# Routing weights spread over partitions by transfers through HBM instead of products on TensorE

### What does this kernel compute?

```python
xn = layernorm(x)
# branch 1: a recurrence over the 512 steps of a batch, 64 states
A = -softplus(A_log); Delta = softplus(xn @ Wd.T + bd)          # one Delta per row
dA = exp(A * Delta);  dB = (dA - 1) / (A + 1e-6) * (xn @ WB.T + bB)
Ct = shifted_cumprod(dA); s = cumsum(dB / (Ct + 1e-6))
Y = (Ct * Ct * s) @ Wo.T + bo
# branch 2: 16 experts, 4 chosen for each row, inner size 64, and a shared expert
scores = sigmoid(xn @ gate_w.T); idx = top4(scores + gate_b)
comb = scores at idx, divided by their sum, times 2.5           # 16 weights per row
for e in range(16):
    y += comb[:, e] * (silu(xn @ gate_e.T) * (xn @ up_e.T)) @ w2_e.T
y += (silu(xn @ gate_s.T) * (xn @ up_s.T)) @ w2_s.T
out = x + Y + y
```

### What does the change do?

The transposed weights and delta (32 rows, `rows_t`) are stored to a scratch array in HBM, one store for each tile. Loads with a broadcast source bring the two rows of a pair back over 64 partitions each, two pairs to a load, into four buffers `cb`; delta comes back over the 64 partitions of a state half. `cast` and `delta` leave TensorE's list, and the selector array and the split of the weights into high and low parts go. In the first two tiles the product is weighted as before, from `cb`; in the last two (`direct`) VectorE first multiplies the up product with its weights in PSUM and then with silu. One ring bank goes over to the up products, which have three. All engines have new orders, and SyncE has one of its own. The negated mean is made once, and the normalization adds it.

```diff
-DELTA = EXPERTS + 1
-ROW = EXPERTS + 3
-KSEL = 72
+DELTA = EXPERTS
+ROW = 72
+ROWS = 32
-ROUTE_STEPS = 13
-SILU_BUFS = 3
-V_BUFS = 18
+ROUTE_STEPS = 11
+SILU_BUFS = 4
+V_BUFS = 16
+EARLY = 2
+CB_BUFS = 4
...
-warm0 turn0 turn1 warm1 open0 open1 up0 gate1 gate2 turn2 gate3 up1 proj0 proj1 gate4 up2 logits0 up3 gate5
-up4 gate6 turn3 turn4 up5 up6 proj2 proj3 gate7 gate8 logits1 up7 gate9 up9 gate10 up10 spread0 spread1 gate11
-cast0 up11 gate12 cast1 gate13 up12 cast2 gate14 delta0 gate15 up13 up14 cast3 cast4 gate16 down0 cast5 gate17
-up15 down1 up16 cast6 gate18 up18 down2 gate19 up19 gate20 down3 cast7 spread2 gate21 up20 spread3 cast9 down4
-gate22 delta1 up21 down5 gate23 gate24 cast10 up22 down6 up23 down7 cast11 gate25 cast12 gate26 down8 cast13
-up24 cast14 down9 down10 down11 up25 cast15 gate27 cast16 up27 cast18 down12 gate28 down13 cast19 down14
-gate29 cast20 cast21 down15 down16 gate30 up28 cast22 down17 down18 up29 gate31 cast23 up30 cast25 down19
-gate32 up31 cast26 down20 down21 down22 gate33 gate34 cast27 up32 down23 cast28 down24 cast29 down25 cast30
-down26 up33 gate35 cast31 down27 cast32 up34 down28 cast34 down29 cast35 down30 down31 down32 down33 down34
-down35"""
+warm0 turn0 turn1 warm1 open0 open1 gate1 up0 turn2 proj0 gate2 gate3 proj1 up1 turn3 logits0 up2 gate4 gate5
+up3 proj2 up4 gate6 up5 gate7 gate8 turn4 spread0 up6 spread1 gate9 up7 proj3 up9 gate10 gate11 gate12 up10
+up11 up12 gate13 down0 down1 gate14 logits1 down2 up13 gate15 down3 up14 down4 gate16 gate17 down5 up15 gate18
+up16 up18 down6 gate19 up19 down7 gate20 spread2 gate21 spread3 down8 down9 down10 down11 gate22 down12 up20
+gate23 down13 down14 up21 down15 up22 down16 gate24 gate25 up23 gate26 down17 down18 up24 down19 gate27 up25
+down20 up27 down21 down22 gate28 down23 gate29 gate30 up28 gate31 up29 gate32 up30 down24 down25 up31 down26
+gate33 gate34 up32 up33 down27 up34 gate35 down28 down29 down30 down31 down32 down33 down34 down35"""
 ACT_ORDER = """
-table0 acalc0 table1 wh1 norm1 wh0 xh0 xh1 wh4 wh2 wh3 silu0 wh6 wh7 wh8 silu1 xh2 wh5 silu2 wh11 bs0 silu3
-lt1 wh10 silu4 wh9 table2 sig0 table3 xh3 xh4 silu5 silu6 bs2 lt2 lt3 silu7 silu8 bs3 table4 sig1 table5 silu9
-routedt0 silu10 routedt1 wh12 silu11 high0 silu12 high1 silu13 silu14 table6 decay0 table7 silu15 high3 silu16
-silu17 high4 square0 silu18 route24 high5 silu19 routedt2 high6 high7 silu20 silu21 routedt3 silu22 table8
-decay1 table9 high8 high9 silu23 high10 silu24 high11 square1 high12 high13 silu25 silu26 high14 silu27 high15
-high16 high17 high18 silu28 high19 silu29 high20 high21 silu30 high22 silu31 silu32 high23 high25 silu33
-silu34 high26 high27 high28 high29 high30 high31 silu35 high32 high34 high35"""
+table0 acalc0 table1 wh1 xh0 wh0 norm1 xh1 wh2 wh3 wh4 wh9 wh7 silu0 wh5 silu1 xh2 lt0 bs0 wh6 wh8 bs1 lt1
+silu2 xh3 silu3 table2 sig0 table3 silu4 silu5 silu6 lt2 bs2 wh11 silu7 routedt0 xh4 routedt1 wh12 silu8 silu9
+wh10 bs3 silu10 silu11 lt3 high0 high1 table4 decay0 table5 silu12 high2 high3 high4 silu13 table6 sig1 table7
+high5 silu14 silu15 high6 high7 square0 silu16 silu17 silu18 silu19 high8 high9 high10 routedt2 silu20 high11
+routedt3 high12 high13 silu21 high14 high15 high16 table8 decay1 table9 high17 silu22 silu23 high18 high19
+silu24 high20 high21 silu25 silu26 high22 square1 high23 silu27 silu28 silu29 silu30 high24 high25 high26
+silu31 high27 high28 silu32 high29 silu33 silu34 high30 high31 silu35 high33 high34 high35"""
 DVE_ORDER = """
-stats0 aggr0 mom0 stats1 aggr1 adve0 mom1 adve1 adve2 adve3 shift1 norm0 adve4 stats2 aggr2 xl0 mom2 adve5 xl1
-wl2 wl4 norm2 adve6 wl3 adve7 stats3 xl2 adve8 aggr3 mom3 adve9 v0 stats4 lt0 v1 aggr4 mom4 zprep0 v2 v3 bs1
-v4 route0 soft0 wl9 route1 soft1 xl3 xl4 soft2 route3 v5 v6 route4 route5 soft3 zprep1 route6 route7 v7 v8
-route8 soft4 route9 soft5 route10 route11 route12 route13 soft6 route14 soft7 v9 soft8 wl10 v10 h0 soft9 v11
-h1 route16 h2 v12 route17 route18 high2 route19 v13 h3 v14 cumprod0 route21 h4 h5 route22 v15 route23 soft10
-soft11 v16 v17 db0 v18 h6 wl11 route25 rec1 rec3 h7 rec2 rec0 v19 h9 low7 cumsum0 v20 v21 cumprod1 h10 v22
-tail1 low10 h11 v23 cteps1 h12 h13 v24 rec6 h14 h15 v25 v26 db1 h16 out0 h18 h19 rec5 rec7 h20 low18 rec4 v27
-h21 v28 v29 h22 h23 cumsum1 h25 v30 tail2 h26 out1 v31 high24 tail3 h27 low26 low25 h28 h29 v32 h30 v33 out2
-h31 h32 v34 v35 low32 high33 h34 h35 low34 low35 out3"""
+stats0 aggr0 mom0 stats1 aggr1 adve0 mom1 norm0 adve1 adve2 adve3 shift1 adve4 stats2 aggr2 adve5 mom2 wl1
+adve6 xl0 xl1 wl3 wl4 norm2 adve7 wl2 stats3 adve8 aggr3 adve9 mom3 xl2 stats4 norm3 aggr4 v0 mom4 wl6 zprep0
+xl3 v1 v2 route0 soft0 route1 v3 route3 soft1 route4 soft2 route5 soft3 route6 soft4 route7 soft5 route8
+route9 route10 v4 v5 wl11 xl4 v6 v7 v8 v9 h0 h1 h2 low0 low1 h3 h4 cumprod0 db0 cteps0 v10 rec2 zprep1 rec0
+v11 rec1 soft6 route11 h5 h6 soft7 h7 v12 rec3 route12 v13 v14 route14 v15 route15 soft8 v16 route16 h9
+route17 soft9 v17 soft10 cumsum0 route19 tail0 soft11 route20 h10 route21 h11 low9 low10 low8 h12 h13 low11
+low12 h14 low13 h15 h16 v18 v19 out0 h18 tail1 h19 v20 cumprod1 h20 v21 v22 rec4 v23 h21 rec6 h22 v24 h23 rec5
+v25 v26 rec7 db1 h25 h26 cumsum1 v27 v28 h27 tail3 low24 low25 h28 v29 out1 v30 h29 h30 v31 h31 v32 v33 h32
+v34 h34 high32 v35 h35 low33 low34 low35 out2 out3"""
 POOL_ORDER = """
-rstd0 rstd1 wl1 wl0 rstd2 wl6 wl7 wl5 rstd3 norm3 rstd4 norm4 wl8 route2 pick0 route15 low0 low1 low2 route20
-low3 cteps0 low5 low4 wl12 low6 z0 tail0 low8 low9 low11 low12 low13 low14 low15 low16 low17 low19 low20 z1
-low21 low22 low23 low24 low27 low28 low29 low30 low31 low33"""
+rstd0 rstd1 wl0 rstd2 wl5 wl7 rstd3 wl8 rstd4 norm4 route2 wl9 wl12 wl10 low2 low3 low4 low5 low6 route13 z0
+low7 route18 low14 low15 low16 cteps1 low17 low18 low19 low20 low21 low22 low23 z1 tail2 low26 low27 low28
+low29 low30 low31 low32"""
+SP_ORDER = """
+store0 store1 load0 load1 delta0 load2 load3 load4 load5 load6 store2 load7 store3 load8 delta1 load9 load10
+load11 out0 load12 load13 load14 load15 out1 out2 out3 out4"""
...
-        ring_ps = [bank("ring0"), bank("ring1")]
+        ring_ps = bank("ring")
         gate_ps = [bank("gate0"), bank("gate1")]
-        up_ps = [bank("up0"), bank("up1")]
+        up_ps = [bank("up0"), bank("up1"), bank("up2")]
...
+        def direct(n):
+
+            return n // STEPS >= EARLY and n % STEPS < PAIRS
+
+        def wait_h(eng, i):
+
+            n = DOWNS.index(divmod(i, PAIRS))
+            if has(POOL_ORDER, "h", n):
+                eng.wait_ge(h_pool, count(POOL_ORDER, "h", n))
+            else:
+                eng.wait_ge(h_dve, count(DVE_ORDER, "h", n))
+
+        def weighted(eng, n):
+
+            b, e = DOWNS[n]
+            i, m = b * PAIRS + e, b * STEPS + e
+            eng.wait_ge(v_done, m + 1)
+            if i >= H_BUFS:
+                wait_low(eng, DOWNS.index(divmod(i - H_BUFS, PAIRS)))
+            if direct(m):
+                eng.wait_ge(silu_done, m + 1)
+                return eng.tensor_tensor(h[:, i % H_BUFS, :], silu[:, m % SILU_BUFS, :], up_ps[i % 3][:], ALU.mult)
+            return eng.tensor_tensor(h[:, i % H_BUFS, :], v[:, i, :], weight_rows(eng, i), ALU.mult)
+
+        def wait_product(eng, n):
+
+            if direct(n):
+                wait_h(eng, n // STEPS * PAIRS + n % STEPS)
+            else:
+                eng.wait_ge(v_done, n + 1)
+
+        def weight_rows(eng, i):
+
+            c = i // 2
+            eng.wait_ge(cb_in[c % CB_BUFS], 32 * (c // CB_BUFS + 1))
+            return cb[:, c % CB_BUFS, i % 2, :]
...
+            for what, n in items(SP_ORDER):
+                if what == "store":
+
+                    sp.wait_ge(routed_t_done[n], 1)
+                    sp.dma_start(scratch[n], rows_t[:, cols(n)]).then_inc(stored[n], 16)
+                if what == "delta":
+
+                    for half in range(2):
+                        b = 2 * n + half
+                        sp.wait_ge(stored[b], 16)
+                        sp.dma_start(delta_b[attn_half(b), n, :],
+                                     scratch[b, DELTA:DELTA + 1, :].to_broadcast([STATES, TILE])).then_inc(
+                                         delta_in[n], 16)
+                if what == "load":
+
+                    b, j = divmod(n, PAIRS // 2)
+                    sp.wait_ge(stored[b], 16)
+                    if n >= CB_BUFS:
+                        free = 2 * (n - CB_BUFS) + 1
+                        if free // PAIRS < EARLY:
+                            wait_h(sp, free - 1)
+                            wait_h(sp, free)
+                        else:
+                            sp.wait_ge(v_done, free // PAIRS * STEPS + free % PAIRS + 1)
+                    pairs = scratch[b, 4 * j:4 * j + 4, :].rearrange("(q e) t -> e q t", e=2)
+                    for e, half in enumerate((slice(0, INTER), slice(INTER, P))):
+                        sp.dma_start(cb[half, n % CB_BUFS, :, :],
```

(159 more changed lines are left out.)

13 lines of the change are left out of this document (3 added, 10 removed).

### What did one profiled run look like?

One profiled execution on the slowest core, in us unless ns is written; L12 is line 12 of the kernel. 1 busy time (PEld: TensorE's weight loads), 2 busy tenths in 40 slices (PEclk: granted clock), 3 DMA queues, 4 the chain that ended last, 5 costly groups with the idle time before them and its releaser, 6 DMA issues.

```text
span 109.8 us, 1680 instructions
## 1 busy us (share of the span) xinstructions
PE 99.5 (91%) x458; PEld 74.7 (68%) x458; DVE 95.6 (87%) x251; ACT 70.2 (64%) x123; POOL 64.3 (59%) x67
## 2 busy tenths in 40 slices
PE   6969998919999999999889998997999999999980
PEld 2325786718766887788667884884788788689870
DVE  0389999986998999999999999969998998989860
ACT  4197787947999889964388954770754456446310
POOL 7076559999001085627653673864779976499400
PEclk9999999999999999999999999999999999999999
DMA  2899910000000000000000000000200002002002
GB/s 61 238 362 417 362 69 3 0 0 6 0 0 3 0 0 0 3 6 0 0 0 0 0 0 0 3 0 0 96 6 0 0 0 96 3 0 96 9 0 96
DMA packets 2458, 5.30 MB, mean 48 GB/s; under 512 B 400, under 2 KB 1040, under 8 KB 2320
## 3 DMA queue, kind: packets, MB, share of 16 engines
q1 hardware_dynamic: 2160, 5.11, 12.8%
q10 hardware_dynamic: 288, 0.08, 0.3%
HBM read 4.14 MB, written 1.05 MB: 47 GB/s over the span
## 4 chain that ended last, share of the span: by engine, by line
PE 46%; DVE 19%; POOL 10%; issue 10%; ACT 7%; DMA 3%; POOLq 1%; DVEq 0%; ACTq 0%
PE ring L869 6%; POOL hl L389 5%; PE y L839 5%; PE y L844 5%; PE y L840 5%; PE gate L839 4%; PE gate L844 4%; PE gate L840 4%; PE up L844 4%; PE up L839 4%; PE up L840 4%; DMA xr<-x_rows 3%; DVE stats L610 3%; DVE v L802 3%; ACT L520 2%
## 5 line engine op out<-in xcount | busy, mean ns | idle before, releaser
L389 POOL TENSOR_TENSOR hl<-h,hh 128x512 fp32r<-128x512 f32 x24 | 32.9, 1379 | 18.8 <-ACT hh L599 14.3
L599 ACT ACTIVATE hh<-h 128x512 fp32r<-128x512 f32 x31 | 19.4, 629 | 18.0 <-DVE h L816 14.0
L816 DVE TENSOR_TENSOR h<-v,ring 128x512 f32<-128x512 f32 x32 | 21.0, 674 | 1.6 <-PE ring L869 1.4
L802 DVE TENSOR_TENSOR v<-silu,up 128x512 f32<-128x512 f32 x32 | 21.3, 674 | 1.1 <-issue 0.8
L591 ACT ACTIVATE silu<-gate 128x512 f32<-128x512 f32 x32 | 18.7, 591 | 5.5 <-PE gate L844 4.8
L839 PE MATMUL gate<-xh,wh 128*128 128x512 f32 (+1 forms) x37 | 14.8, 400 | 0.5 <-ACT silu L591 0.3
L844 PE MATMUL gate<-xl,wh 128*128 128x512 f32 (+1 forms) x37 | 14.6, 394 | 0.0
L840 PE MATMUL gate<-xh,wl 128*128 128x512 f32 (+1 forms) x37 | 14.3, 387 | 0.0
L869 PE MATMUL ring<-routed_t,pick 72*128 72x512 f32 x32 | 13.1, 414 | 1.3 <-DVE h L816 1.2
L520 ACT ACT_TABLE_LOAD x10 | 12.8, 1283 | 1.8 <-PEq L1011 1.6
L839 PE MATMUL y<-hh,wh 128*128 128x512 f32 (+1 forms) x36 | 13.3, 370 | 0.2 <-POOL hl L389 0.2
(11 more groups left out here) (122 smaller groups left out, 186.7 us busy)
## 6 DMA issues: line engine op xcount, KB each, us to landing
w<-weights SPq DMA_DIRECT2D x2, 512.0 KB, 6.3
xt<-x_cols SPq DMA_DIRECT2D x1, 1024.0 KB, 10.4
xr<-x_rows SPq DMA_DIRECT2D x3, 256.0 KB, 7.8
out<-xt SPq DMA_DIRECT2D x3, 256.0 KB, 2.4
w<-weights SPq DMA_DIRECT2D x1, 640.0 KB, 7.8
xr<-x_rows SPq DMA_DIRECT2D x2, 128.0 KB, 3.8
w<-weights SPq DMA_DIRECT2D x1, 256.0 KB, 4.3
out<-xt SPq DMA_DIRECT2D x2, 128.0 KB, 1.9
```

What stands on the lines that cost most here:

```text
L389: return eng.tensor_tensor(hl[:, n % SPLIT_BUFS, :], hidden(n), hh[:, n % SPLIT_BUFS, :].bitcast(F32), ALU.subtract)
L599: act.activation(hh[:, n % SPLIT_BUFS, :], hidden(n), ACT.Copy).then_inc(high_act, 1)
L802: dve.tensor_tensor(v[:, i % V_BUFS, :], silu[:, n % SILU_BUFS, :], up_ps[i % 2][:], ALU.mult).then_inc(v_done, 1)
L816: dve.tensor_tensor(h[:, i % H_BUFS, :], v[:, i % V_BUFS, :], ring("cast", n)[:], ALU.mult).then_inc(h_done, 1)
```

### How fast was the old version?

| | |
|---|---|
| median of three runs | 112.68 us |
| profiled execution, its time | 111.59 us |
| its span | 109.8 us |
| TensorE (PE) busy | 99.5 us (91%), 458 matmuls |
| VectorE (DVE) busy | 95.6 us (87%) |
| ScalarE (ACT) busy | 70.2 us (64%) |
| GpSimd (POOL) busy | 64.3 us (59%) |
| granted TensorE clock | full in all 40 slices |
| moved by DMA | 5.30 MB |

### What was expected?

TensorE and VectorE were both full where the change acts, and VectorE was not relieved: 97.6 us busy + 9 idle at the ends + 2.5 in the middle = 109 span, plus 1.8 = 110.8 us, 8 in 10 between 107.3 and 114.6.

### Faster or slower?

Change in run time: +3.2%.

| | before | after |
|---|---|---|
| median | 112.14 us (4 runs) | 115.59 us (4 runs, 114.76 to 116.53) |
| ratio | | 1.032, 95% interval 1.017 to 1.046 |
| profiled execution: time, span | 111.59, 109.8 us | 116.53, 114.7 us |
| PE busy | 99.5 us, 458 matmuls | 97.3 us, 422 matmuls |
| DVE busy | 95.56 us | 95.56 us |

The change makes the kernel slower, by 1.7 to 4.6%.

The account below looks back on a forecast made before the run.

Parts of the forecast that it names:

- the transfers have room: Loads of weights: 512 KB perhaps 3 to 5 us each, sixteen over some 70 us, four buffers deep; no wait added.
- The operations in between: In both halves, about ten VectorE operations lie between the routing's end and the first use of its weights.
- the round trip: Store, load and semaphore before the first weighted product; feared longer than the operations covering it, VectorE waiting some 3 us.
- The sum for VectorE: VectorE over the whole kernel: about 2 us more work, its busy time going from 95.6 to about 97.6 us.
- 2.5 us idle in the middle: VectorE between the first and last ten us: half of its 5 us idle expected to remain with TensorE relieved.
- The other side that I named: VectorE waits some 3 us at each half's first weighted product, SBUF products slow to 0.86 us: 115.5 us; slower 0.23.
- this end: The outcome that the whole kernel gets slower by over 1%, given a chance of 0.23.

### Why was the prediction wrong?

**The main cause: the bytes of the loads, in two bursts.** The weights that TensorE used to repeat over the partitions are now 8.4 MB of DMA. With those loads left out and everything else kept, the kernel took 107.5 us instead of 115.6; with half their bytes, and every issue and wait kept, 107.7. VectorE sat idle for weights 8.0 us in the kernel with the change, and 1.0 us with half the bytes.

**The step that failed was "the transfers have room".** From the 2.4 us of a store of 256 KB with the DMA engines nearly idle I put a load of 512 KB at perhaps 3 to 5 us, spread sixteen loads over some 70 us, and gave them no term in the sum. But they cannot spread: a tile's weights exist only once its routing is done, the four buffers hold those of one tile, and two tiles are routed at once. In the burst each half of a load landed 5.3 us after its issue (median; up to 8.1). At 236 GB/s, 512 KB take 0.524 MB / 236 GB/s = 2.2 us, and VectorE uses a load up in two products of 0.68 us, 1.4 us. It waited 2.87 us for the first load, then 0.96 and 0.90 us for later ones, and 2.16 and 1.14 us at the second burst, 8.0 us in all.

**The operations in between did not cover the round trip.** The prediction counted about ten VectorE operations between the routing's end and the first weighted product. In the kernel with the change there were eight in the first half, and from the last routing step at 26.66 us they lasted to 32.6 us; the first load was there at 35.5 us. With half the bytes that wait was 1.00 us instead of 2.87.

**The rate was another surprise.** Each load is two transfers, each to 64 of the 128 partitions, and the burst ran at 236 GB/s with the DMA engines full. Runs twice as long (249 GB/s) and rows not shared (247 GB/s) changed little, and the kernel took 115.2 and 114.8 us; the same bytes in transfers of 512 KB to all 128 partitions came at 322 GB/s, and the kernel took 110.7 us, against 112.3 for the kernel before. How much of that is the partitions and how much the larger transfers, no run separates. Loads of own rows to all partitions ran at 408 GB/s early in the run with the buffers filled once, with VectorE busy all the while; what holds the shared rows at 322 stays open. The Trainium skill says in "SBUF — State Buffer", Door 1, that the rate depends on how many of 16 ports the partitions reach, and that the lower or the upper 64 partitions reach 8. By that rule half the ports would mean half the rate; the runs agree in direction, with 236 against 322 GB/s. The Trainium skill, "DMA: Bandwidth & Descriptors", Rules for kernel authors, advises one transfer to 128 partitions over two to disjoint halves. The runs agree, with 110.7 against 115.6 us.

**Two followers, each about 2 us.** First, one load of the second tile stood in SyncE's list behind a store that waited for the third tile's routing; issued ahead of it, the kernel took 113.1 us. Second, TensorE starved behind VectorE: from 36 to 44 us it was busy 4.6 of 8 us, and then its granted clock fell from full to half (2.4 to 1.2 GHz), a product from 0.23 to 0.43 us. Products of zeros in the gaps held the clock at 1.0, and the kernel took 113.8 us with the loads as they were; the waits for weights were 6.5 us in that run, so part of the gain came through them. One of the three falls of the clock, near 60 us, followed a gap of 2.1 us that is there without the loads too. Whether the two followers add up was not tried. The Trainium skill, "TensorE: Matmul & The Clock Gate", Part 1, states these two levels, with the lower one after idleness. The trace agrees on the levels; TensorE was not idle throughout before the fall, but busy 4.6 of 8 us.

**The sum for VectorE was about 2 us too high.** I expected about 2 us more work on VectorE; it was 95.56 us before and after, and several operations came out cheaper than counted (the state product 685 ns instead of 1044, a normalization 379 instead of 416). I expected 2.5 us idle in the middle; there were 11.6. Without the loads the kernel took 107.5 us, 3.6% less than the kernel before and below the 110.8 us that I forecast: VectorE was busy 95.1 us there instead of 97.6, and idle 10.6 instead of 11.5.

**The other side that I named came true by half.** It said 115.5 us, by waits at the first weighted product and at the second half, and by products that slow down to 0.86 us. The waits came, and came again for later loads; the products did not slow in that kernel, 682 ns. Its number, so near the measured 115.6, is luck: two waits of 3 us and 16 products slower by 0.15 us (0.86 instead of 0.71) come to 8.4 us, which over 110.8 would have been 119 us. I gave this end 0.23 because I had priced a load alone rather than eight in a row.

### What carries over to other kernels?

When work moves from an engine to DMA, price the burst and not the average: bytes that can only start after a late event, divided by the rate with all transfers in flight, against the time in which the consumer uses them up. Write to all 128 partitions in one transfer (here 110.7 us instead of 115.6), and let no transfer that is ready stand behind one that must wait (113.1). A starved TensorE can cost more than its idle time: here its clock fell to half afterwards, and holding it up gave 1.8 us.

### What did the hardware show that was not expected?

Transfers of 256 KB to 64 partitions moved 236 to 249 GB/s (36 to 40 us) with the DMA engines full, whether from one shared row of HBM or from rows of their own, in runs of 2 or 4 KB; transfers of 512 KB to 128 partitions 322 GB/s with a shared row, and 408 GB/s early in the run in which the buffers were filled once, with own rows in runs of 4 KB or more. A transfer to 64 partitions held SyncE for a median of 607 ns, one to 128 partitions for 363 ns. A VectorE product of two SBUF operands (682 ns) was no slower than one that reads PSUM (675 ns); in the run without loads, though, single ones of them took up to 1.79 us and the mean was 768 ns, which nothing here explains.
